# Loads in halves, y turned earlier and made by two engines, z ahead of y, last tile in column halves

### What is the reference?

```python
# x, ctx: (4, 512, 512) f32; U: (8, 512, 64), V: (8, 64, 512), W1: (512, 512), W2: (512, 8)
def fp8_quant_dequant(x):                 # one scale for the whole tensor
    scale = 448.0 / max(abs(x).max(), 1e-12)
    return clip(x * scale, -448, 448).astype(float8_e4m3fn).astype(float32) / scale

def xattn(input, weight, bias):
    return einsum('bmk,bkn->bmn', fp8_quant_dequant(input), fp8_quant_dequant(weight)) + bias

def ffn(x):
    h = relu(einsum('bsd,de->bse', x, W1) + b1)
    alpha = softmax(einsum('bse,ek->bsk', h, W2) + b2)
    vx = einsum('krd,bsd->bskr', V, x)
    uvx = einsum('kdr,bskr->bskd', U, vx)
    return einsum('bsk,bskd->bsd', alpha, uvx)

x = x + tanh(g_xattn) * xattn(layernorm(x), ctx, mask)
x = x + tanh(g_ffn) * ffn(layernorm(x))
```

### What was edited?

The loads of x of batches 0 to 2 and of ctx of batch 0 go in halves, with a semaphore for each half; U is loaded ahead of the last batch of ctx, and the small loads (b2, b1, W2) go from ScalarE's queue to the end of SyncE's. The maximum of ctx 0 is taken in two halves. On TensorE, the filler products (`keep_warm`) stand ahead of the wait for cq, 16 more stand before the rest of V, the turns of y tiles 2 and 3 of batch 0 go between the matmuls of V product 1, and the first two attention tiles of batch 1 start on the first half of cq. y of batch 1 is made as float32 by VectorE and as float16 by ScalarE. In every batch z goes ahead of y of the next batch on ScalarE, VectorE and SyncE. The last tile's O product, addition and store are done in two column halves.

```diff
@@ -36,6 +36,7 @@
     W = T * D
     HW = W // 2
     HS = S // 2
+    HD = D // 2
 
     with ExitStack() as stack:
         def sb(name, shape, dt=F32):
@@ -95,7 +96,7 @@
         wtop = sb("wtop", [P, 3])
         wup = sb("wup", [P, 3])
         wdown = sb("wdown", [P, 3])
-        amax = sb("amax", [P, 2, B])
+        amax = sb("amax", [P, 2, B + 1])
         amax2 = sb("amax2", [P, 2])
         aall = sb("aall", [P, 2])
         qrec = sb("qrec", [P, 2])
@@ -150,8 +151,9 @@
             return m16[:, t].rearrange("p c s -> p (c s)")
 
 
-        x_begun = sem("x_begun")
+        x_begun = [sem(f"x_begun{b}") for b in range(B - 1)]
         x_loaded = [sem(f"x_loaded{b}") for b in range(B)]
+        ctx_begun = sem("ctx_begun")
         ctx_loaded = [sem(f"ctx_loaded{b}") for b in range(B)]
         w_loaded = [sem(f"w_loaded{n}") for n in range(3)]
         gates_loaded = sem("gates_loaded")
@@ -244,22 +246,37 @@
                 sp.dma_start(cx[:, b, :].rearrange("p (c n) -> p c n", n=D),
                              ctx_in[b].rearrange("(c p) n -> p c n", p=P)).then_inc(ctx_loaded[b], 16)
 
-            for t in range(0, T, 2):
-                sp.dma_start(x[:, t:t + 2, :], x_in[0, t * P:(t + 2) * P, :].rearrange("(t p) d -> p t d", p=P))\
-                  .then_inc(x_loaded[0] if t else x_begun, 16)
-            load_x(1)
-            load_ctx(0)
-            load_x(2)
+            def load_x_half(b, h):
+                sp.dma_start(x[:, b * T + 2 * h:b * T + 2 * h + 2, :],
+                             x_in[b, h * HS:(h + 1) * HS, :].rearrange("(t p) d -> p t d", p=P))\
+                  .then_inc(x_loaded[b] if h else x_begun[b], 16)
+
+            def load_ctx0_half(h):
+                sp.dma_start(cx[:, 0, h * HW:(h + 1) * HW].rearrange("p (c n) -> p c n", n=D),
+                             ctx_in[0, h * HS:(h + 1) * HS, :].rearrange("(c p) n -> p c n", p=P))\
+                  .then_inc(ctx_loaded[0] if h else ctx_begun, 16)
+
+            for b in range(2):
+                for h in range(2):
+                    load_x_half(b, h)
+            load_ctx0_half(0)
+            load_ctx0_half(1)
+            load_x_half(2, 0)
+            load_x_half(2, 1)
             sp.dma_start(W1_raw, W1_in.rearrange("(c p) e -> p c e", p=P)).then_inc(w_loaded[0], 16)
             load_x(3)
             sp.dma_start(V_raw, V_in.rearrange("k r d -> (k r) d").rearrange("(e p) d -> p e d", p=P))\
               .then_inc(w_loaded[1], 16)
             load_ctx(1)
             load_ctx(2)
-            load_ctx(3)
             for c in range(C):
                 sp.dma_start(U_raw4[:, c], U_in[:, c * P:(c + 1) * P, :].rearrange("k p r -> p k r"))\
                   .then_inc(w_loaded[2], 16)
+            load_ctx(3)
+            sp.dma_start(b2[:, :], b2_in.unsqueeze(0).to_broadcast([P, K])).then_inc(small_loaded, 16)
+            sp.dma_start(b1[:, :], b1_in.rearrange("(c p) -> p c", p=P),
+                         allow_slow_non_contiguous=True).then_inc(small_loaded, 16)
+            sp.dma_start(W2[:, :, :], W2_in.rearrange("(c p) k -> p c k", p=P)).then_inc(small_loaded, 16)
 
             def turn_xq(b, halves=range(2)):
                 for h in halves:
@@ -303,17 +320,26 @@
             store(0, 2)
             store(0, 3)
             for b in range(1, B):
-                for t in range(T):
+                turn_z(b, 0)
+                for t in range(1, T):
                     turn_z(b, t)
                     if b + 1 < B:
-                        turn_y(b + 1, t)
+                        turn_y(b + 1, t - 1)
+                if b + 1 < B:
+                    turn_y(b + 1, T - 1)
                 store(b, 0)
                 store(b, 1)
                 if b + 2 < B:
                     turn_xq(b + 2)
                 store(b, 2)
-                store(b, 3)
-            sp.wait_ge(out_stored, 16 * B * T)
+                if b + 1 < B:
+                    store(b, 3)
+
+            for h in range(2):
+                sp.wait_ge(result_ready, B * T + h)
+                sp.dma_start(out[B - 1, 3 * P:, h * HD:(h + 1) * HD], x[:, B * T - 1, h * HD:(h + 1) * HD])\
+                  .then_inc(out_stored, 16)
+            sp.wait_ge(out_stored, 16 * (B * T + 1))
 
 
         @block.gpsimd
@@ -369,11 +395,11 @@
             add_mask(1, (0, 1))
             pool.wait_ge(wscale_ready, 1)
             g.tensor_scalar(eye_up[:, 0, :], ident[:, :], wup[:, 1:2], 1.0, ALU.mult, ALU.mult).then_inc(eye_up_ready, 1)
+            add_mask(1, (2, 3))
             pool.wait_ge(w_hi_ready, 1)
             g.tensor_scalar(W1_raw, W1_raw, wup[:, 0:1], 1.0, ALU.mult, ALU.mult).then_inc(w1_scaled, 1)
             pool.wait_ge(w1_scaled, 1)
             g.tensor_tensor(W1_lo[:, :, :], W1_raw, W1_hi[:, :, :], ALU.subtract).then_inc(w1_lo_ready, 1)
-            add_mask(1, (2, 3))
             pool.wait_ge(qscale_ready[0], 1)
             pool.wait_ge(qscale_ready[1], 1)
             pool.wait_ge(gates_ready, 1)
@@ -397,10 +423,6 @@
             act.dma_start(gates[:, 0:1], g_xattn.unsqueeze(0).to_broadcast([P, 1])).then_inc(gates_loaded, 16)
             act.dma_start(gates[:, 1:2], g_ffn.unsqueeze(0).to_broadcast([P, 1])).then_inc(gates_loaded, 16)
             act.dma_start(maskrow[:, :], mask_in.rearrange("b o d -> o (b d)")).then_inc(mask_loaded, 16)
-            act.dma_start(b2[:, :], b2_in.unsqueeze(0).to_broadcast([P, K])).then_inc(small_loaded, 16)
-            act.dma_start(b1[:, :], b1_in.rearrange("(c p) -> p c", p=P),
-                          allow_slow_non_contiguous=True).then_inc(small_loaded, 16)
-            act.dma_start(W2[:, :, :], W2_in.rearrange("(c p) k -> p c k", p=P)).then_inc(small_loaded, 16)
 
             def norm_x(b):
                 act.wait_ge(ln_ready, b + 1)
@@ -480,7 +502,12 @@
                 act.wait_ge(ln1_ready, b)
                 nc.scalar.activation(y_tile(b, t), x[:, b * T + t, :], ACT.Identity,
                                      bias=nmr[:, B, t:t + 1], scale=rstd[:, B, t:t + 1]).then_inc(y_ready, 1)
-                if b > 1:
+                hi_x1(b, t)
+
+            def hi_x1(b, t):
+                if b == 1:
+                    act.wait_ge(ln1_ready, b)
+                else:
                     act.wait_ge(yT_landed[t], 16 * (b - 1))
                 nc.scalar.activation(hi_of(y16, t), x[:, b * T + t, :], ACT.Identity,
                                      bias=nmr[:, B, t:t + 1], scale=rstd[:, B, t:t + 1]).then_inc(y_hi_ready, 1)
@@ -511,11 +538,11 @@
             scale_half(0, 1, 0)
             scale_half(0, 1, 1)
             turn_out_xq()
+            scale_half(0, 0, 1)
             act.wait_ge(wscale_ready, 2)
             act.wait_ge(w_summed, 3)
             for e in range(E):
                 hi_chunk(2, ut_turned, UT_hi, ut_hi_ready, e)
-            scale_half(0, 0, 1)
             for e in range(E):
                 lo_chunk(ut_rest, UT_lo, ut_lo_ready, e)
             norm_pair(0)
@@ -530,8 +557,8 @@
             relu_half(0, 0, 3)
             scale_half(1, 1, 0)
             norm_pair(1)
+            scale_half(1, 1, 1)
             hi_pair(1)
-            scale_half(1, 1, 1)
             for e in range(C):
                 relu_half(0, 1, e)
             exp_low(0, 0, slice(0, 2))
@@ -542,7 +569,7 @@
             hi_z(0, 2)
             hi_z(0, 3)
             for t in range(T):
-                norm_x1(1, t)
+                hi_x1(1, t)
             scale_half(2, 0, 1)
             scale_half(2, 1, 0)
             scale_half(2, 1, 1)
@@ -563,10 +590,13 @@
                 exp_low(b)
                 if further:
                     scale_half(b + 2, 1, 1)
-                for t in range(T):
+                hi_z(b, 0)
+                for t in range(1, T):
                     hi_z(b, t)
                     if ahead:
-                        norm_x1(b + 1, t)
+                        norm_x1(b + 1, t - 1)
+                if ahead:
+                    norm_x1(b + 1, T - 1)
 
 
         @block.vector
@@ -583,8 +613,8 @@
 
             def moments(b):
                 for t in range(T):
-                    if b == 0 and t < 2:
-                        dve.wait_ge(x_begun, 16)
+                    if b < B - 1 and t < 2:
+                        dve.wait_ge(x_begun[b], 16)
                     else:
                         dve.wait_ge(x_loaded[b], 16)
                     link(v.bn_stats(bn[:, b, t, :], x[:, b * T + t, :]))
@@ -601,9 +631,15 @@
                 dve.wait_ge(ctx_loaded[b], 16)
                 link(v.tensor_reduce(amax[:, 1, b:b + 1], cx[:, b, :], AX.X, ALU.max, apply_absolute_value=True))
 
+            def ctx0_max(h):
+                dve.wait_ge(ctx_loaded[0] if h else ctx_begun, 16)
+                at = B * h
+                link(v.tensor_reduce(amax[:, 1, at:at + 1], cx[:, 0, h * HW:(h + 1) * HW], AX.X, ALU.max,
+                                     apply_absolute_value=True))
+
             def all_max(which):
```

(115 more changed lines are left out.)

### Where does the old version spend its time?

The page is one execution under the profiler, slowest core; times in us unless marked ns, Lnnn a source line. Parts: engine busy times, 40 slices in busy tenths (PEclk is TensorE's granted clock), DMA queues, the critical chain, the costliest instruction groups (busy, mean ns, idle before and its releaser), DMA issues.

```text
span 224.5 us, 2862 instructions
## 1 busy us (share of the span) xinstructions
PE 183.8 (82%) x1049; PEld 111.0 (49%) x1049; DVE 144.4 (64%) x262; ACT 114.9 (51%) x156; POOL 51.6 (23%) x92
## 2 busy tenths in 40 slices
PE   0570075939899798997699998999999899999994
PEld 0210065936777586442488743344664334475441
DVE  0588999896859498884892848796584741005522
ACT  2188885997787553518976967303106711211300
POOL 2258859580000000050008050003404000000000
PEclk9999999976999999999799999999999999999999
DMA  3899999000020220424990026973002994000652
GB/s 94 319 365 386 388 366 146 0 4 0 0 50 0 47 47 3 93 58 82 160 265 0 3 47 118 190 197 105 0 0 47 154 189 176 0 3 0 131 151 93
DMA packets 50224, 25.12 MB, mean 112 GB/s; under 512 B 43041, under 2 KB 43041, under 8 KB 50209
## 3 DMA queue, kind: packets, MB, share of 16 engines
q1 hardware_dynamic: 48720, 24.91, 43.3%
q10 hardware_dynamic: 1490, 0.03, 0.4%
HBM read 11.57 MB, written 4.19 MB: 70 GB/s over the span
## 4 chain that ended last, share of the span: by engine, by line
PE 46%; SPq 15%; DVE 13%; ACT 9%; DMA 7%; issue 5%; POOL 4%; POOLq 0%; DVEq 0%; ACTq 0%
PE prod L899 11%; PE prod L901 10%; PE prod L903 10%; PE side L940 6%; SPq L261 5%; SPq L244 4%; PE side L1000 3%; DMA zT<-z 3%; SPq L240 2%; DMA zT<-in_L_ffn_U 2%; ACT y L485 2%; ACT xn L481 2%; DVE cq L658 2%; PE prod L929 2%; DVE cx L646 2%
## 5 line engine op out<-in xcount | busy, mean ns | idle before, releaser
L899 PE MATMUL prod<-yT,W_hi 128*128 128x256 f16 (+1 forms) x96 | 30.3, 316 | 5.4 <-issue 3.8
L901 PE MATMUL prod<-yT,W_hi 128*128 128x256 f16 (+1 forms) x96 | 30.4, 317 | 0.0
L903 PE MATMUL prod<-yT,W_lo 128*128 128x256 f16 (+1 forms) x96 | 30.3, 316 | 0.0
L361 POOL TENSOR_TENSOR x<-x,tmask 128x512 f32<-128x512 f32 x16 | 19.9, 1270 | 37.8 <-DVE cq L658 37.8
L899 PE MATMUL prod<-UT_hi,zT 128*128 128x512 f16 x64 | 24.3, 380 | 2.0 <-DMA zT<-z 1.9
L901 PE MATMUL prod<-UT_lo,zT 128*128 128x512 f16 x64 | 24.3, 379 | 0.0
L903 PE MATMUL prod<-UT_hi,zT 128*128 128x512 f16 x64 | 24.3, 379 | 0.0
L1000 PEld LDWEIGHTS side<-W,hT 128*128 128x128 f32 x128 | 20.1, 188 | 2.4 <-ACT hT L466 0.6
L466 ACT ACTIVATE hT<-prod,b,wdown 128x512 f32<-128x512 f32 x8 | 6.2, 778 | 29.4 <-PE prod L903 29.4
L901 PE MATMUL prod<-VT_lo,yT 128*128 128x512 f16 x56 | 21.2, 379 | 0.0
L903 PE MATMUL prod<-VT_hi,yT 128*128 128x512 f16 x56 | 21.2, 379 | 0.0
(11 more groups left out here) (134 smaller groups left out, 377.6 us busy)
## 6 DMA issues: line engine op xcount, KB each, us to landing
cx<-in_ctx SPq DMA_DIRECT2D x4, 1024.0 KB, 14.6
out<-x SPq DMA_DIRECT2D x16, 256.0 KB, 2.4
x<-in_x SPq DMA_DIRECT2D x3, 1024.0 KB, 14.4
x<-in_x SPq DMA_DIRECT2D x2, 512.0 KB, 5.9
hT<-in_L_ffn_W SPq DMA_DIRECT2D x1, 1024.0 KB, 15.8
yT<-in_L_ffn_V SPq DMA_DIRECT2D x1, 1024.0 KB, 14.7
zT<-in_L_ffn_U SPq DMA_DIRECT2D x4, 256.0 KB, 9.3
zT<-z SPq DMA_TRANSPOSE x16, 3.1
```

Of the source, the lines that this page charges most:

```text
L361: g.tensor_tensor(xt, xt, tmask[:, b, :], ALU.add).then_inc(mask_added, 1)
L899: mm(dst, a_hi(c), m_hi(c), start=(c == 0), stop=False)
L901: mm(dst, a_hi(c), m_lo(c), start=False, stop=False)
L903: last = mm(dst, a_lo(c), m_hi(c), start=False, stop=(c == 3))
```

### How long did it take before?

| | before |
| --- | --- |
| median of 3 runs (lowest to highest) | 227.0 us (226.14 to 227.11) |
| profiled execution, its time | 226.52 us |
| its span in the profile | 224.5 us |
| TensorE (PE) busy | 183.8 us, 82% |
| VectorE (DVE) busy | 144.4 us, 64% |
| ScalarE (ACT) busy | 114.9 us, 51% |
| GpSimd (POOL) busy | 51.6 us, 23% |
| read from HBM, written | 11.57 MB, 4.19 MB |
| mean granted TensorE clock | 0.977 of full speed |

### What did the forecast say?

TensorE is busy 82%, but where the change acts, loads and VectorE's maxima bound up to about 50 us, and making y twice. Terms sum to 8.4 us, about 8 kept: 219 us, range 215 to 223.5.

### Did it help?

Faster: a run takes 4.8% less time than it did.

| | before | after |
| --- | --- | --- |
| median of 4 runs (lowest to highest) | 226.57 us (225.48 to 227.11) | 215.57 us (214.57 to 216.21) |
| profiled execution, its time | 226.52 us | 216.21 us |
| its span | 224.5 us | 214.4 us |
| TensorE busy | 183.8 us, 82% | 181.4 us, 85% |
| mean granted TensorE clock | 0.977 | 0.992 |

The kernel became faster: ratio 0.9516, 95% interval 0.947 to 0.9562, 11.0 us by the medians. The profiled pair differs by 10.1 us of span. TensorE's work is nearly the same; what went is time in which it stood, and products at the lower clock.

A forecast was written before the change was run, and what follows sets the result against it.

The forecast's parts named there:

- Opening: Stage before the first hidden product of batch 0: filler, U and context scale changes return 2.2 us in sum.
- the filler moved ahead of the wait for cq: Opening: filler products move ahead of that wait, the second half of cq then limits, about 1.2 us comes back.
- U ahead of ctx and the earlier scales: Opening: U lands before the last context batch, context scale worked out before the grid of x; 1 us.
- the last load still ends the stage: Opening: split first loads feed VectorE sooner, but the last load ends the stage, so they were given nothing.
- Batch 0, second half: TensorE waits 1.6 us for yT; turns inside V1 and attention of batch 1 on half of cq save about 2 us.
- y of batch 1: Before batch 1's first hidden product: two-engine y and earlier moments ready tiles 0 and 1 about 2.5 us sooner; counted 2 us.
- 0.8 us of clock: Batch 1 hidden: about 1.6 us lost at the lower clock; a shorter stop should return half, 0.8 us.
- z ahead of y: Batches 1 to 3: waits for zT are 1.9 us; putting z ahead of y returns about 1 us.
- Last tile: End of the kernel: half of the 0.75 us addition and a smaller store return 0.4 us.
- The strongest way to the other side: Later weighing and later y stop TensorE in its densest stretch, clock falls, ends near 229 us; slower given 0.04.

### Why was the prediction right in its direction, and short by 3.4 us?

Forecast were 219 us (215 to 223.5) from a sum of 8.4 us; measured was 215.57 us, within the range. The main cause of the measured 11.0 us is that TensorE no longer stands, nor runs at its lower clock, for want of operands that other engines prepare. Two groups of such waits carry over half of it, 2.9 us each in the profiled pair: the waits for z between the O products of batches 1 and 2, and the making of y of batch 1. With the order of z and y alone put back, the kernel needed 2.7 us more from its first hidden product to the end; with y of batch 1 alone made by ScalarE again, 2.0 us more; with its moments alone gathered in the old order, 1.1 us more.

- Opening, forecast 2.2 us, measured 2.3 us in the profiled pair: right in sum by luck, wrong in its parts. In a profiled run of the same opening whose clock was up behind 50 us the gain is 3.9 us (first hidden product at 59.3 us, against 63.16 before). The forecast gave 1.2 us to the filler moved ahead of the wait for cq; with the filler alone put back the kernel took 215.8 us against 215.57, a difference within the noise. It gave 1 us to U ahead of ctx and the earlier scales; the scale of ctx was ready at 42.3 us in place of 44.5, and only half of those 2.2 us is this order, since the maximum of ctx before it already ended 1.0 us earlier. It gave nothing to the loads in halves, "the last load still ends the stage"; that step failed. With x of batches 1 and 2 and ctx of batch 0 loaded whole (together with changes in a much later stage) attention started 0.74 us later, because the high part of V reached TensorE 1.27 us later and the clock fell there.
- Batch 0, second half (two tiles of y turned inside a V product, attention of batch 1 begun on half of cq), forecast 2 us, measured 1.5 us. The waits were named rightly: that for yT fell from 1.58 to 0.54 us, and that for cq ahead of attention, 0.58 us, is gone. What is left of the first is the chain from the turn over ScalarE to VectorE, which now ends 0.7 us behind V product 1. This part was not run by itself.
- y of batch 1 (made by two engines, its moments gathered earlier), forecast 2 us and 0.8 us of clock, measured 1.98 + 0.94 = 2.9 us: right in sum. In parts: the stop shrank by 2.9 us, not 2, and all of 1.7 us of lower clock came back, not half; against that stand three new stops of together 1.7 us in the trace, two of which wait for VectorE to free a bank. The forecast had no such term. With y made by ScalarE alone and the moments in the old order, both at once, the stop was 2.68 us and the clock fell again, which cost 1.7 us, yet the kernel lost only the sum of the two single losses, 3.1 us, as the wait for a bank shrank from 1.64 us (y by ScalarE alone) to 0.35 us.
- z ahead of y, forecast 1 us, measured 2.9 us: the term that was mis-sized. It was taken as half of the 1.9 us in the list of TensorE's waits. Nothing justified the half, and the 1.9 us were short too: read from start to start, the six stops before were 0.73, 0.26, 0.10, 1.14, 0.14 and 0.52 us, together 2.9, of which the list leaves out what lies under a product's modelled end. All six are gone. On the kernel before, this order alone gave 2.5 us in the trace, and 227.32 us became 223.56 us. The two longest of the six, from the trace of the kernel before:

```profile
139.36 0.38 PE L903 MATMUL prod<-UT_hi,zT 128*128 128x512 f16 x1
140.31 0.39 PE L899 MATMUL prod<-UT_hi,zT 128*128 128x512 f16 x1 [0.57 <-DMA zT<-z]
...
177.27 0.38 PE L903 MATMUL prod<-UT_hi,zT 128*128 128x512 f16 x1
178.63 0.39 PE L899 MATMUL prod<-UT_hi,zT 128*128 128x512 f16 x1 [0.98 <-DMA zT<-z]
```

- Last tile, forecast 0.4 us, measured 0.5 us: the last addition shrank from 0.75 to 0.48 us, and from its end to the end of the span it is 2.1 us in place of 2.4. Not run by itself.
- The strongest way to the other side, a stop in TensorE's densest stretch behind which the clock falls, did not come: the clock stays up there. The stops that it feared are there, 0.55 us in V product 3 and 0.55 us in hidden of batch 1, and small.

The profiled pair's terms sum to 10.1 us; the medians differ by 11.0 us, as the profiled run of the changed kernel, 216.21 us, is the slowest of its four.

### What carries over to other kernels?

Size a stop of TensorE from the start of one product to the start of the next, less the steady step of that form (0.2155 us here for 512 columns), and not from the list of waits, which here showed 1.9 of 2.9 us. When one engine feeds two consumers through one queue, put first what is needed first; here ScalarE, VectorE and SyncE were changed together, and no run separates them. When the parts of a change meet in one stage, expect part of each gain to turn into a wait for the next resource, here PSUM banks that VectorE had yet to free.

### What did the runs show of the hardware that was not expected?

The same opening ran in two ways. Granted clock and busy times of the changed kernel and of the one with the order of z and y back, whose opening is the same, in one stretch each (columns as above):

```profile
50.00:53.00 3.00, 3.00 (x13) 2.30 (x12) 2.30 (x4) 1.94 (x4) 0.00 (x0) 0.50 0.00 0
```

```profile
51.00:53.00 2.00, 2.00 (x18) 1.93 (x17) 2.00 (x5) 1.59 (x4) 0.00 (x0) 1.00 0.00 0
```

In the first the clock is at the lower level (1.2 GHz) behind a stop of 1.29 us, in the second, behind a stop of the same place and length, at the upper, and hidden of batch 0 starts at 60.86 against 59.27 us. That is 1.6 us, more than several parts of this change are worth, so that their medians hide or invent a gain (215.65 us with the moments' order back, which its trace shows to be 1.1 us worse). The second run had its stretch at the lower level too, but earlier (0.50 from 34 to 36 us), and attention still started at 47.26 us, against 47.22. So the stretch at the lower level moves from run to run of one opening, and its price moves with it. What decides its place was not found.

VectorE's smallest operations can take 1.1 us. Its timeline after, and GpSimd's:

```profile
27.66 0.17 DVE L664 TENSOR_SCALAR wtop<-wtop 128x2 f32<-128x2 f32 x1
27.87 1.13 DVE L666 TENSOR_SCALAR wtop<-wtop 128x2 uint32<-128x2 uint32 x1
29.03 0.17 DVE L669 RECIPROCAL wup<-wtop 128x2 f32<-128x2 f32 x1
29.11 1.12 DVE L670 TENSOR_SCALAR wdown<-wtop 128x2 f32<-128x2 f32 x1
```

```profile
27.70 2.51 POOL L387 TENSOR_TENSOR x<-x,tmask 128x512 f32<-128x512 f32 x2
```

Both long ones fall on GpSimd's two mask additions of 1.25 us each, and end as these end, at 29.0 and 30.2 us; the kernel before had one of 0.70 us. About 1.9 us of VectorE's time in its busiest stretch goes so (0.5 us in the kernel before), which took back most of what the earlier loads had given it: one maximum of x ended 2.9 us sooner (26.97 against 29.86 us), the last one only 1.2 us (34.7 against 35.9 us). One run moved the mask additions without taking them away. With x of batches 1 and 2 and ctx of batch 0 loaded whole they began 1.27 us later, and of the two held operations the first, now ahead of them, was short:

```profile
28.82 0.21 DVE L664 TENSOR_SCALAR wtop<-wtop 128x2 uint32<-128x2 uint32 x1
29.07 0.17 DVE L667 RECIPROCAL wup<-wtop 128x2 f32<-128x2 f32 x1
29.15 1.12 DVE L668 TENSOR_SCALAR wdown<-wtop 128x2 f32<-128x2 f32 x1
```

```profile
28.97 2.50 POOL L385 TENSOR_TENSOR x<-x,tmask 128x512 f32<-128x512 f32 x2
```

The hold moves with the additions. It also says why VectorE's last maximum of x was no later with whole loads: the 0.9 us that this operation no longer lost made up for most of the 1.28 us by which the maximum ahead of it ended later (28.25 against 26.97 us). The Trainium skill, page SBUF — State Buffer, section "SBUF: two separate sides", says that a VectorE operation in one of its two-port modes, or with two inputs in SBUF, and GpSimd compete for one pair of ports, an exclusive lock held for a whole instruction, the later one blocking fully. The trace agrees in the ends of the operations; that the small ones ran in such a mode no row shows.
